# Windowed attention on one core: the mask and the softmax denominators move onto TensorE

## The chip, the core and the metric

The kernel runs on 1 of the 8 cores of one Trainium2 chip. The metric is the device time of one execution in microseconds (us). A core has five engines that run their own instruction streams and meet at semaphores: TensorE (PE in the rows, with its weight loads as PEld), VectorE (DVE), ScalarE (ACT), GpSimd (POOL) and SyncE (SP), which here only issues DMAs.

## The reference, cut to what matters

Input x is 8 sequences of 512 tokens with 128 numbers each. First comes one multi-query attention with layer norms, then six layers, each of them windowed attention and a feed-forward part, then a layer norm and the residual. The part that the change touches, per layer and head (16 heads of 64, windows of 32 queries that look at 64 keys: their own window and the one before):

```python
q = l2norm(q) * qs ; k = l2norm(k) * ksc          # then rotated by position
sim = einsum('bhwie,bhwje->bhwij', bq, bk2) * QK_SCALE
mask = (it < jb) | (it > jb + w) | (jb == -1)
sim = where(mask, -finfo.max, sim)
attn = softmax(sim, -1)
out = einsum('bhwij,bhwje->bhwie', attn, bv2)
```

The softmax is exp(sim - row maximum) divided by its sum over the 64 keys. Then follow `out @ Wo + x`, and `x + (a * gelu(gate)) @ W2 + b2` with a layer norm ahead of it.

## The kernel before, in words

The six layers run in `layers_stage`. A tile is 128 tokens, and a cycle of the loop takes two tiles (256 tokens, half a sequence), so there are 6 x 8 x 2 = 96 cycles. Work is pipelined across cycles: in one cycle the engines are at different tiles. The order of each engine is written out by hand in `CYCLE`; a token is a step and a tile, counted from the cycle's first tile (S:0, S:1; O:-2 is a tile of the cycle before). An engine does its steps strictly in this order, each behind its semaphore waits, so a late step holds up all behind it.

The steps of a tile, in the order of its data:

- XSa, XSd (ScalarE, GpSimd): the shifted input, split in a high and a low part.
- Pq, Pk, Pv (TensorE): six 128x512 matmuls each into the one PSUM tile `proj`. Pk and Pv may start only when the step before has been read out of it. Qq, Qk (ScalarE) square it; Cq, Ck (VectorE) multiply it by the cosine and sine tables (two instructions, by_cos and by_sin); Rq, Rk sum the squares; EV (ScalarE) copies v out to SBUF.
- IG and N (ScalarE, GpSimd): inverse norms; Aq, Ak, Mq, Mk (GpSimd): the two products added and scaled.
- Tq, Tk (TensorE): eight transposes; EQ, EK (ScalarE): copies to `qT`, `kT`.
- MK (ScalarE): copies the mask, 128x1024, into the PSUM tile `score`; S (TensorE): 64 small matmuls (64 rows by 32 columns of the array) add the scores on it.
- MX, SB (VectorE): row maximum and subtraction; EXP (ScalarE); RS (VectorE): sum over the keys and its reciprocal.
- X (TensorE): eight transposes of the exponentials; EX (ScalarE): the copy to `pT`.
- VM (SyncE): ten DMAs per tile lay v out by windows in `v_win`; V (TensorE): 64 small matmuls of pT with v_win; R (VectorE): V's result times the reciprocal, into `attn`.
- O (TensorE): eight transposes; EO (ScalarE): the copy; W: the product with Wo for both tiles; WX (VectorE) adds it to x.
- The feed-forward part, once per cycle for two tiles: XF, mean, XC, FSQ, var, FV, FP, spread, XM, XH, XL, GG, GEL (gelu, with a table load ahead of it and one behind), AA, AM, F4, XN.

PSUM holds `proj`, `score` and two ring tiles. The steps in `RINGS` take the two ring tiles in turn, in TensorE's order; `take()` makes a step wait until the reader of the tile's last user is done (`RELEASE`). At a change of layer the weights are split anew (`NQ`, `NT`, `NF`, `NL` in the code), in ordinary cycles nothing of this runs.

What orders the work around the change is these lists, and the waits in `step` of each engine:

## Time and profile before

| | us |
|---|---|
| median of 3 runs | 3841.8 (3834.81 to 3846.06) |
| the profiled execution, its own time | 3841.8 |
| its span, first to last instruction | 3840.0 |
| TensorE busy | 3533.7 (92% of the span) |
| TensorE weight loads busy | 2914.2 (76%) |
| VectorE busy | 2989.6 (78%) |
| ScalarE busy | 2672.1 (70%) |
| GpSimd busy | 2341.3 (61%) |

How to read it: the busy time of an engine is the union of its instructions' times. Matmuls are pipelined, a row of the timeline is as long as the step takes from its first start to its last end, and the next step may start before that end. The first fifth of the span is the first attention; the cycles of the layers run from about 796 us to 3795 us. The mean granted clock of TensorE over the span is 0.975 of its full speed.

### The profile page before, as it was taken

Reading aid. Unit: us, or ns where it says so; the run is one execution under the profiler, and the core shown is the slowest. Engines: PE = TensorE matmul, PEld = TensorE weight load, DVE = VectorE, ACT = ScalarE, POOL = GpSimd, SP = SyncE. Lnnn points to the kernel's source line nnn. Section 1 sums busy time; section 2 is a strip of 40 time slices with the busy share of each in tenths; the row PEclk is TensorE's granted clock in tenths of the full one; section 3 lists DMA queues with packets and bytes.
Section 4 is the critical chain, followed back from the end, with each engine's and each line's share of the span. In section 5 each row is a group of like instructions: output and inputs, shape, how many; then the busy total and the mean of one; then the engine's idle time right before and its main releaser. Section 6 shows DMA issues by size and latency. Waiting matters only on the chain. (4 is left out here: it accounts for less than half of the span.)

```text
span 3840.0 us, 161505 instructions
## 1 busy us (share of the span) xinstructions
PE 3533.7 (92%) x67306; PEld 2914.2 (76%) x67306; DVE 2989.6 (78%) x4277; ACT 2672.1 (70%) x4153; POOL 2341.3 (61%) x2770
## 2 busy tenths in 40 slices
PE   5888888589999999999999999999999999999995
PEld 3555555378888888888888887888888888788884
DVE  3445554588889888898888888888888888888884
ACT  2444444368777778877778877888777887788873
POOL 1010000567777777777777776777777777677762
PEclk9999999799999999999999999999999999999997
DMA  1000000132222232222322223222232222222222
GB/s 54 4 3 3 5 3 4 41 84 72 66 70 65 69 90 71 68 66 71 89 66 66 66 71 89 66 66 66 71 88 66 66 70 63 71 66 67 71 61 65
DMA packets 161765, 228.37 MB, mean 59 GB/s; under 512 B 42258, under 2 KB 60632, under 8 KB 161496
## 3 DMA queue, kind: packets, MB, share of 16 engines
q1 hardware_dynamic: 161624, 226.85, 22.4%
q8 instruction: 44, 0.72, 0.1%
q14 instruction: 97, 0.79, 0.1%
HBM read 21.00 MB, written 4.19 MB: 7 GB/s over the span
## 5 line engine op out<-in xcount | busy, mean ns | idle before, releaser
L1106 POOL TENSOR_TENSOR by_cos<-by_cos,by_sin 128x1024 f32<-128x1024 f32 x384 | 921.8, 2401 | 52.0 <-DVE by_sin L1464 52.0
L1112 POOL TENSOR_TENSOR by_cos<-by_cos,norms 128x1024 f32<-128x1024 f32 x384 | 724.4, 1909 | 1.5 <-issue 1.5
L1462 DVE TENSOR_TENSOR by_cos<-proj,turns 128x1024 f32<-128x1024 f32 x384 | 470.0, 1224 | 212.4 <-ACT squares L1358 211.8
L1184 PE MATMUL proj<-qkv_hi,xs_hib 128*128 128x512 f32 x1152 | 524.1, 455 | 59.7 <-DVE by_sin L1464 43.5
L1358 ACT ACTIVATE squares<-proj 128x1024 f32<-128x1024 f32 x384 | 392.6, 1022 | 195.1 <-PE proj L1186 184.6
L1338 ACT ACTIVATE vb<-proj 128x1024 f32<-128x1024 f32 x192 | 195.3, 1017 | 425.5 <-PE proj L1186 391.9
L1464 DVE TENSOR_TENSOR by_sin<-proj,turns 128x1024 f32<-128x1024 f32 x384 | 466.1, 1214 | 0.0
L1468 DVE TENSOR_REDUCE sumsb<-squares 128x16 f32<-128x1024 f32 x384 | 463.9, 1208 | 1.5 <-DVE w_lo L1523 1.5
L1186 PE MATMUL proj<-qkv_hi,xs_lob 128*128 128x512 f32 x1152 | 459.5, 399 | 0.0
L1185 PE MATMUL proj<-qkv_lo,xs_hib 128*128 128x512 f32 x1152 | 458.3, 398 | 0.0
L1193 PE MATMUL ring<-ident,by_cos 128*128 128x128 f32 x3072 | 406.6, 276 | 12.0 <-DVE b L1519 10.7
L657 DVE TENSOR_REDUCE a_row_max<-a_score 128x1 f32<-128x128 f32 (+3 forms) x512 | 238.6, 487 | 211.6 <-PE a_score L310 207.2
L1193 PEld LDWEIGHTS ring<-ident,by_cos 128*128 128x128 f32 x3072 | 353.1, 142 | 59.3 <-DVE attnb L1499 23.3
L1247 PE MATMUL ring<-attnT,wo 128*128 128x256 f32 x1536 | 349.1, 380 | 1.5 <-ACT attnT L1338 1.2
L1184 PEld LDWEIGHTS proj<-qkv_hi,xs_hib 128*128 128x128 f32 x1152 | 219.2, 190 | 145.5 <-DVE by_sin L1464 92.8
L1247 PEld LDWEIGHTS ring<-attnT,wo 128*128 128x128 f32 x1536 | 285.4, 191 | 37.2 <-issue 1.6
L1233 PE MATMUL ring<-v_win,pTb 64*32 64x64 f32 x24576 | 288.6, 228 | 16.0 <-DVE xT L1566 10.1
L1212 PE MATMUL score<-kTb,qTb 64*32 64x64 f32 x24576 | 286.0, 226 | 10.7 <-issue 10.7
L506 ACT ACTIVATE a_probs<-a_scoreT 128x512 f32<-128x512 f32 (+1 forms) x384 | 186.7, 532 | 146.3 <-PE a_scoreT L323 140.7
L1233 PEld LDWEIGHTS ring<-v_win,pTb 64*32 64x32 f32 x24576 | 257.4, 106 | 35.6 <-issue 33.9
L1212 PEld LDWEIGHTS score<-kTb,qTb 64*32 64x32 f32 x24576 | 256.6, 105 | 30.2 <-issue 13.3
L272 POOL TENSOR_TENSOR a_rstdb<-a_varb,minus_half 128x4 f32<-128x4 f32 x24 | 24.2, 1009 | 408.8 <-DVE a_varb L619 408.8
(173 smaller groups left out, 8180.1 us busy)
## 6 DMA issues: line engine op xcount, KB each, us to landing
v_win<-vb SPq DMA_DIRECT2D x1152, 128.0 KB, 2.4
v_win<-vb SPq DMA_DIRECT2D x768, 64.0 KB, 2.0
in_qkv<-L_ffn_Wqkv SPq DMA_DIRECT2D x12, 768.0 KB
wo<-L_ffn_Wo SPq DMA_DIRECT2D x6, 512.0 KB, 3.9
x_tok<-L_attn_x SPq DMA_DIRECT2D x8, 256.0 KB, 4.6
residual<-x_tok SPq DMA_DIRECT2D x8, 256.0 KB, 2.0
o_x<-residual SPq DMA_DIRECT2D x1, 2048.0 KB, 7.7
out<-o_x SPq DMA_DIRECT2D x8, 256.0 KB, 2.3
```

The lines of the kernel that those rows point to most:

```text
L1106: nc.gpsimd.tensor_tensor(both, both, by_sin[:, j, :], ALU.add).then_inc(e[f"{w_}_added"].sem, 1)
L1112: nc.gpsimd.tensor_tensor(heads, heads, inverse, ALU.mult).then_inc(e[f"{w_}_ready"].sem, 1)
L1184: nc.tensor.matmul(out, xs_hi[:, tile], qkv_hi[:, cols], start=True, stop=False)
L1185: nc.tensor.matmul(out, xs_hi[:, tile], qkv_lo[:, cols], start=False, stop=False)
L1186: last = nc.tensor.matmul(out, xs_lo[:, tile], qkv_hi[:, cols], start=False, stop=True)
L1193: last = nc.tensor.transpose(out[:, i * P:(i + 1) * P], by_cos[:, t % 2, j, i * P:(i + 1) * P], ident[:, :])
L1212: last = nc.tensor.matmul(score[queries, at:at + KEYS], qT[rows, t % 2, i, queries], keys, start=False, stop=True, skip_group_check=True)
L1233: last = nc.tensor.matmul(out[queries, at:at + DH], pT[rows, i, queries], v_win[rows, t % 2, n, i, :], start=True, stop=True)
L1247: last = nc.tensor.matmul(out[:, 0:HS], wo[:, i, :], attnT[:, i, :], start=(i == 0), stop=(i == PAIRS - 1))
L1462: nc.vector.tensor_tensor(of_heads(by_cos[:, t % 2, j, :]), heads, table(0), ALU.mult)
L1464: nc.vector.tensor_tensor(swapped, heads, table(1), ALU.mult).then_inc(e[f"{w_}_rotated"].sem, 1)
L1468: nc.vector.tensor_reduce(sums[:, t % 2, j, :, 0], squares[:, :].rearrange("p (h d) -> p h d", d=DH), AX.X, ALU.add).then_inc(e[f"{w_}_sum ...
```

## The change

Four parts, all in the six layers:

1. The mask is no longer copied into `score` by ScalarE (MK is gone). S itself begins with two matmuls of a bf16 identity with a 128x512 mask, one for each bank of `score`. Tiles with an odd number use the constant mask; for the even ones, where a sequence's first tile has another mask in its first 32 rows, SyncE copies 32 rows into `mask_now`, once per cycle, behind the v_win DMAs of VM:0.
2. The sum over the keys is no longer made by VectorE (RS is gone). v and v_win get a 65th column of ones, so V's output has the sum beside each head's 64 numbers.
3. 65 columns for 16 heads don't fit one PSUM tile. V writes its first half (heads of four pairs) into `score`, which SB has read by then, and the second into a ring tile. R works in halves: a reciprocal of 8 numbers per partition and a product of 512. S of the next tile waits until R's first half has read `score`. `pv_full`, `recip` and `attn` count twice per tile.
4. The orders of TensorE, ScalarE, VectorE and GpSimd are written anew.

```diff
--- before.py
+++ after.py
...
+VW = DH + 1
...
-LAST_COPIED = (("q_T", "k_T"), ("q_T", "k_T"))
+LAST_COPIED = (("q_T", "k_T"), ("k_T", "q_T"))
...
-    "Act": "XSa:2 XSa:3 EV:1 EQ:0 IG:1 XF EXP:-1 Qq:2 FSQ EK:0 EX:-1 MK:0 EO:-2 Qk:2 EV:2 EO:-1 EQ:1 Qq:3 IG:2 "
-    "MK:1 XH EXP:0 EK:1 Qk:3 GEL EX:0",
...
+    "Act": "XF XSa:2 EQ:0 EV:1 EO:-2 EXP:-1 Qq:2 IG:1 EX:-1 EK:0 FSQ Qk:2 XSa:3 EK:1 EV:2 EO:-1 IG:2 EQ:1 Qq:3 "
+    "XH EXP:0 EX:0 Qk:3 GEL",
...
-RELEASE = {"Tq": ("q_T", 1), "Tk": ("k_T", 1), "X": ("pT", 1), "V": ("attn", 1), "O": ("oT", 1), "W": ("x_mid", 1),
+RELEASE = {"Tq": ("q_T", 1), "Tk": ("k_T", 1), "X": ("pT", 1), "V": ("attn", 2), "O": ("oT", 1), "W": ("x_mid", 1),
...
-        **each("masked", "s_full", "row_max", "shifted", "exp", "denom", "recip", "pT_full", "pT", "pv_full", "attn"),
+        "masked": Events(sem("masked"), 16, LEAD + 1),
+        **each("s_full", "row_max", "shifted", "exp", "pT_full", "pT"),
+        **twice("pv_full", "recip", "attn"),
...
-        v = sb("vb", [P, TILES, 2, PAIRS, DH])
-        v_win = sb("v_win", [P, 2, WINDOWS, PAIRS, DH])
+        v = sb("vb", [P, TILES, 2, PAIRS, VW])
+        v_win = sb("v_win", [P, 2, WINDOWS, PAIRS, VW])
...
-        denom, recip = sb("denomb", [P, 2, H]), sb("recipb", [P, 2, H])
+        recip = sb("recipb", [P, 2, 2, HALF])
...
-                    wait_tile(sp, "pv_full", t - 2, when)
+                    wait_tile(sp, "pv_full", t - 2, when, 2)
...
+                    if t % PER == 0:
+                        base, p = when
+                        wait_tile(sp, "s_full", t - 2, when)
+                        sp.sem_inc(sp_ready, 1)
+                        mask = c["mask_first" if (p + t // PER) % HALVES == 0 else "mask_win"]
+                        sp.dma_start(c["mask_now"][0:WINDOW, :], mask[0:WINDOW, :]).then_inc(e["masked"].sem, 16)
...
                 elif kind == "S":
-                    wait_tile(pe, "masked", t, when)
+                    if t % PER == 0:
+                        base, p = when
+                        pe.wait_ge(e["masked"].sem, e["masked"].at((p + t // PER) * 16 + 16, base))
+                    wait_tile(pe, "attn", t - 1, when)
                     first, second = LAST_COPIED[t % PER]
                     wait_tile(pe, first, t, when)
                     wait_tile(pe, second, t, when)
-                    pe.sem_inc(ready, 1)
+                    mask = c["mask_win" if t % PER else "mask_now"]
+                    for a in range(2):
+                        nc.tensor.matmul(score[:, a * 512:a * 512 + 512], ident_bf[:, :], mask[:, :], start=True, stop=True)
                     for i in range(PAIRS):
...
                 elif kind == "V":
                     wait_moved(pe, t, when)
-                    out = take(token, kind, t, when, new)
+                    wait_tile(pe, "shifted", t, when)
+                    second = take(token, kind, t, when, new)
                     wait_tile(pe, "pT", t, when)
                     pe.sem_inc(ready, 1)
-                    for i in range(PAIRS):
-                        for n in range(WINDOWS):
-                            queries = slice(n * WINDOW, (n + 1) * WINDOW)
-                            for a in range(2):
-                                rows = slice(a * KEYS, (a + 1) * KEYS)
-                                at = a * 512 + i * DH
-                                last = nc.tensor.matmul(out[queries, at:at + DH], pT[rows, i, queries],
-                                                        v_win[rows, t % 2, n, i, :], start=True, stop=True)
-                    last.then_inc(e["pv_full"].sem, 1)
+                    for half, out in ((0, score), (1, second)):
+                        for i in range(HALF):
+                            for n in range(WINDOWS):
+                                queries = slice(n * WINDOW, (n + 1) * WINDOW)
+                                for a in range(2):
+                                    rows = slice(a * KEYS, (a + 1) * KEYS)
+                                    at = a * 512 + i * VW
+                                    last = nc.tensor.matmul(out[queries, at:at + VW], pT[rows, half * HALF + i, queries],
+                                                            v_win[rows, t % 2, n, half * HALF + i, :], start=True, stop=True)
+                        last.then_inc(e["pv_full"].sem, 1)
                 elif kind == "O":
                     out = take(token, kind, t, when, new)
-                    wait_tile(pe, "attn", t, when)
+                    wait_tile(pe, "attn", t, when, 2)
...
-            for a in range(2):
-                last = nc.tensor.matmul(score[:, a * 512:a * 512 + 512], ident_bf[:, :], c["mask_win"][:, :],
-                                        start=True, stop=True)
-            last.then_inc(written, 1)
...
-                elif kind == "MK":
-                    mask = c["mask_first" if where(b, p, t)[1] == 0 else "mask_win"]
-                    wait_tile(act, "shifted", t - 1, when)
-                    copy(score[:, :].rearrange("p (a k) -> p a k", a=2),
-                         mask[:, :].unsqueeze(1).broadcast_to([P, 2, 512])).then_inc(e["masked"].sem, 1)
...
                 elif kind == "EX":
-                    wait_tile(act, "pv_full", t - 1, when)
+                    wait_tile(act, "pv_full", t - 1, when, 2)
...
-                elif kind == "RS":
-                    wait_tile(dve, "exp", t, when)
-                    nc.vector.tensor_reduce(denom[:, t % 2, :], probs[:, :, :, :].rearrange("p i a k -> p (i a) k"),
-                                            AX.X, ALU.add).then_inc(e["denom"].sem, 1)
-                    wait_tile(dve, "denom", t, when)
-                    nc.vector.reciprocal(recip[:, t % 2, :], denom[:, t % 2, :]).then_inc(e["recip"].sem, 1)
                 elif kind == "R":
-                    weighted = ring[SLOT[f"V:{in_cycle('V', t)}"]][:, :].rearrange("p (a i d) -> p a i d", a=2, d=DH)
-                    inverse = recip[:, t % 2, :].rearrange("p (i a) -> p a i", a=2)
-                    wait_tile(dve, "recip", t, when)
-                    wait_tile(dve, "oT_full", t - 1, when)
-                    wait_tile(dve, "pv_full", t, when)
-                    nc.vector.tensor_tensor(attn[:, :, :, :].rearrange("p i a d -> p a i d"), weighted,
-                                            inverse.unsqueeze(3).broadcast_to([P, 2, PAIRS, DH]),
-                                            ALU.mult).then_inc(e["attn"].sem, 1)
+                    for half in range(2):
+                        weighted = (score if half == 0 else ring[SLOT[f"V:{in_cycle('V', t)}"]])[:, :]\
+                            .rearrange("p (a n) -> p a n", a=2)[:, :, 0:HALF * VW].rearrange("p a (i d) -> p a i d", d=VW)
+                        if half == 0:
+                            wait_tile(dve, "oT_full", t - 1, when)
+                        wait_tile(dve, "pv_full", t, when, half + 1)
+                        nc.vector.reciprocal(recip[:, half, :, :], weighted[:, :, :, DH]).then_inc(e["recip"].sem, 1)
+                        wait_tile(dve, "recip", t, when, half + 1)
+                        nc.vector.tensor_tensor(attn[:, half * HALF:(half + 1) * HALF, :, :].rearrange("p i a d -> p a i d"),
+                                                weighted[:, :, :, 0:DH],
+                                                recip[:, half, :, :].unsqueeze(3).broadcast_to([P, 2, HALF, DH]),
+                                                ALU.mult).then_inc(e["attn"].sem, 1)
...
+            "mask_now": sb("mask_now", [P, 512], BF16),
```

The order on TensorE, in an ordinary cycle, from the mean step to the third v projection. Names: by_cos feeds the transposes Tq and Tk, probs X, attnb O, v_win V, kTb S; proj<- is a projection, f_rstdb is spread, fsqb is var. Before:

```order
L1257 MATMUL ring0<-xfb,mean_of 128x256 [waits xf]
L1193 MATMUL ring1<-ident,by_cos 128x128 [waits k_ready,attn]
...
L1219 MATMUL ring0<-ident,probs 128x128 [waits exp]
...
L1240 MATMUL ring1<-ident,attnb 128x128 [waits attn,k_T]
...
L1184 MATMUL proj<-qkv_hi,xs_hib 128x512 [waits q_rotated]
...
L1263 MATMUL ring0<-mean_of,fsqb 128x1 [waits f_square,pT]
...
L1233 MATMUL ring1<-v_win,pTb 32x64 [waits pT,v_moved1,oT]
L1233 MATMUL ring1<-v_win,pTb 32x64 x63
L1212 MATMUL score<-kTb,qTb 32x64 [waits k_T,masked,q_T]
L1212 MATMUL score<-kTb,qTb 32x64 x63
L1270 MATMUL ring0<-ident,f_rstdb 128x128 [waits f_rstd]
...
L1184 MATMUL proj<-qkv_hi,xs_hib 128x512 [waits k_rotated]
```

and after:

```order
L1271 MATMUL ring0<-xfb,mean_of 128x256 [waits xf]
...
L1231 MATMUL ring1<-ident,probs 128x128 [waits exp]
...
L1200 MATMUL ring0<-ident,by_cos 128x128 [waits k_ready]
...
L1247 MATMUL score<-v_win,pTb 32x65 [waits pT,v_moved1,shifted]
L1247 MATMUL score<-v_win,pTb 32x65 x31
L1247 MATMUL ring1<-v_win,pTb 32x65 x32
L1191 MATMUL proj<-qkv_hi,xs_hib 128x512 [waits q_rotated]
...
L1277 MATMUL ring0<-mean_of,fsqb 128x1 [waits f_square,k_T]
...
L1213 MATMUL score<-mask_now,ident_bf 128x512 [waits k_T,q_T,attn]
L1213 MATMUL score<-mask_now,ident_bf 128x512
L1224 MATMUL score<-kTb,qTb 32x64 x64
...
L1191 MATMUL proj<-qkv_hi,xs_hib 128x512 [waits k_rotated]
```

V:-1 now stands between Tk:0 and Pk:2, and between Pk:2 and Pv:2 stand var, the masks with S:0, Tk:1 and spread.

The order on ScalarE from the gelu to the copy of v (vb) at the turn of the cycle. qTb is EQ, pTb is EX, xfb is XF, xsb and xs_hib are XSa. Before:

```order
L1434 ACT_TABLE_LOAD
L1434 ACTIVATE hidden<-ring,b 128x256 x2
L1434 ACTIVATE hidden<-ring,b 85x256
L1436 ACT_TABLE_LOAD
L1436 ACTIVATE exp_table<-minus_half 128x1
L1338 ACTIVATE pTb<-ring 128x1024
L1338 ACTIVATE xsb<-xT 64x128 x2
...
L1338 ACTIVATE xsb<-xT 64x128 x2
...
L1338 ACTIVATE vb<-proj 128x8x2x64
...
L1338 ACTIVATE qTb<-ring 128x1024
```

and after:

```order
L1439 ACT_TABLE_LOAD
L1439 ACTIVATE hidden<-ring,b 128x256 x2
L1439 ACTIVATE hidden<-ring,b 85x256
L1441 ACT_TABLE_LOAD
L1441 ACTIVATE exp_table<-minus_half 128x1
...
L1348 ACTIVATE xfb<-xT 64x256
...
L1348 ACTIVATE xsb<-xT 64x128 x2
...
L1348 ACTIVATE xs_hib<-xsb 128x128
L1348 ACTIVATE qTb<-ring 128x1024
...
L1348 ACTIVATE vb<-proj 128x8x2x64
```

EX and one XSa are no longer between the gelu and the copies; XF is, and EQ now stands ahead of the copy of v.

The order on VectorE at the tile of the cycle before (RS:-1 and R:-1), with the semaphores waited for. Before:

```order
L1489 TENSOR_REDUCE denomb<-probs 128x16 [waits exp]
L1492 RECIPROCAL recipb<-denomb 128x16 [waits denom]
L1548 TENSOR_SCALAR f_varb<-ring 128x2 [waits var_full]
L1462 TENSOR_TENSOR by_cos<-proj,turns 128x1024 [waits k_square,k_added,k_T_full]
L1464 TENSOR_TENSOR by_sin<-proj,turns 128x16x2x32
L1499 TENSOR_TENSOR attnb<-ring,recipb 128x2x8x64 [waits pv_full,oT_full,recip]
```

and after:

```order
L1472 TENSOR_REDUCE sumsb<-squares 128x16 [waits q_square,norm]
...
L1498 RECIPROCAL recipb<-score 128x8 [waits pv_full]
L1500 TENSOR_TENSOR attnb<-score,recipb 128x2x4x64 [waits recip]
...
L1498 RECIPROCAL recipb<-ring 128x8 [waits pv_full]
L1500 TENSOR_TENSOR attnb<-ring,recipb 128x2x4x64 [waits recip]
L1550 TENSOR_SCALAR f_varb<-ring 128x2 [waits var_full]
L1466 TENSOR_TENSOR by_cos<-proj,turns 128x1024 [waits k_square,k_added,k_T_full]
```

The sum over the keys is gone from here, and R stands ahead of f_varb and Ck:2 instead of behind them, in two halves.

## Rows read from the trace of the kernel before

**Rows 1.** Busy time per engine, 600 us inside the layers, from windows
```profile
2000.00:2600.00 600.00, 581.29 (x12553) 501.12 (x12552) 519.11 (x618) 471.21 (x699) 444.79 (x534) 0.99 0.27 71
```

**Rows 2.** Mean subtraction, once per cycle, all its runs, from its line
```profile
L1544 DVE TENSOR_TENSOR xcb<-xfb,ring x96: 409/421/423, 796.4 to 3795.2; 128x256 f32<-128x256 f32 x96
```

**Rows 3.** TensorE, one cycle, from timeline: start, length, step, idle before
```profile
2087.39 0.39 PE L1186 MATMUL proj<-qkv_hi,xs_lob 128*128 128x512 f32 x1
2087.62 0.59 PE L1257 MATMUL ring<-xfb,mean_of 128*128 128x256 f32 x2
2088.12 1.09 PE L1193 MATMUL ring<-ident,by_cos 128*128 128x128 f32 x8
2089.05 1.04 PE L1219 MATMUL ring<-ident,probs 128*128 128x128 f32 x8
2090.39 1.09 PE L1240 MATMUL ring<-ident,attnb 128*128 128x128 f32 x8 [0.30 <-ACT kTb L1338]
2091.49 0.50 PE L1184 MATMUL proj<-qkv_hi,xs_hib 128*128 128x512 f32 x1
...
2093.42 1.48 PE L1233 MATMUL ring<-v_win,pTb 64*32 64x64 f32 x128
2094.82 1.47 PE L1212 MATMUL score<-kTb,qTb 64*32 64x64 f32 x128
2096.22 0.43 PE L1270 MATMUL ring<-ident,f_rstdb 128*128 128x128 f32 x2
2096.81 0.50 PE L1184 MATMUL proj<-qkv_hi,xs_hib 128*128 128x512 f32 x1 [0.16 <-DVE by_sin L1464]
...
2099.20 1.04 PE L1193 MATMUL ring<-ident,by_cos 128*128 128x128 f32 x8
2099.99 0.48 PE L1184 MATMUL proj<-qkv_hi,xs_hib 128*128 128x512 f32 x1
...
2108.13 0.27 PE L1281 MATMUL ring<-xn_hib,w_lo 128*128 128x256 f32 x1
2108.33 1.48 PE L1212 MATMUL score<-kTb,qTb 64*32 64x64 f32 x128
...
2110.79 0.28 PE L1281 MATMUL ring<-xn_hib,w_lo 128*128 128x256 f32 x1
2111.04 1.09 PE L1219 MATMUL ring<-ident,probs 128*128 128x128 f32 x8
...
2118.54 0.59 PE L1257 MATMUL ring<-xfb,mean_of 128*128 128x256 f32 x2
```

**Rows 4.** ScalarE, the same cycle, from timeline
```profile
2090.23 1.02 ACT L1338 ACTIVATE pTb<-ring 128x1024 f32<-128x1024 f32 x1
2091.14 1.04 ACT L1338 ACTIVATE score<-mask_win 128x1024 f32<-128x1024 bf16 x1
...
2093.24 1.03 ACT L1358 ACTIVATE squares<-proj 128x1024 f32<-128x1024 f32 x1
...
2109.79 1.19 ACT L1434 ACTIVATE hidden<-ring,b 128x256 f32<-128x256 f32 x3
...
2112.41 1.01 ACT L1338 ACTIVATE pTb<-ring 128x1024 f32<-128x1024 f32 x1
...
2115.06 1.00 ACT L1338 ACTIVATE vb<-proj 128x1024 f32<-128x1024 f32 x1
...
2117.08 0.84 ACT L1338 ACTIVATE xfb<-xT 64x256 f32 x2
```

**Rows 5.** ScalarE at the gelu line: who ended its idle time
```profile
  PE ring L1281: 7.2, 3
```

**Rows 6.** VectorE, the same cycle, from timeline
```profile
2088.25 0.42 DVE L1544 TENSOR_TENSOR xcb<-xfb,ring 128x256 f32<-128x256 f32 x1 [0.18 <-PE ring L1257]
...
2093.72 0.25 DVE L1492 RECIPROCAL recipb<-denomb 128x16 f32<-128x16 f32 x1
```

**Rows 7.** DMA issues of SyncE, the same cycle, from timeline
```profile
2090.76 1.87 SPq L1053 DMA_DIRECT2D v_win<-vb  x3
```

More of the change, by code:

```diff
@@ L95, in _ @@
                 rows = slice(n * WINDOW, (n + 1) * WINDOW)
-                for mask in ("mask_win", "mask_first"):
+                for mask in ("mask_win", "mask_first", "mask_now"):
                     sp.dma_start(c[mask][rows, :], c["mask_win"][0:WINDOW, :]).then_inc(spread, 16)
             sp.wait_ge(loaded, 16 * B)
-            sp.wait_ge(spread, 16 * 2 * (P // WINDOW - 1))
+            sp.wait_ge(spread, 16 * 3 * (P // WINDOW - 1))
         @block.vector
@@ L777 @@
 ROOT_SCALE = 16.0
-LAST_COPIED = (("q_T", "k_T"), ("q_T", "k_T"))
+LAST_COPIED = (("q_T", "k_T"), ("k_T", "q_T"))
 LAG = 2
 CYCLE = {
-    "PE": "Tq:0 V:-2 Pq:2 mean Tk:0 X:-1 O:-2 Pk:2 var V:-1 S:0 spread Pv:2 O:-1 Tq:1 Pq:3 Tk:1 W:-1 Pk:3 GG "
-    "S:1 AA X:0 Pv:3 F4",
-    "Act": "XSa:2 XSa:3 EV:1 EQ:0 IG:1 XF EXP:-1 Qq:2 FSQ EK:0 EX:-1 MK:0 EO:-2 Qk:2 EV:2 EO:-1 EQ:1 Qq:3 IG:2 "
-    "MK:1 XH EXP:0 EK:1 Qk:3 GEL EX:0",
-    "DVE": "R:-2 XC Cq:2 Rq:2 RS:-1 FV Ck:2 R:-1 XM Rk:2 MX:0 SB:0 Cq:3 Rq:3 RS:0 WX:-1 Ck:3 AM Rk:3 XN MX:1 "
-    "SB:1",
-    "Pool": "Mq:0 XSd:2 N:1 Ak:1 Aq:2 FP Mq:1 Mk:1 XSd:3 Ak:2 XL N:2 Aq:3 Mk:2",
+    "PE": "Pq:2 mean X:-1 Tk:0 V:-1 Pk:2 var S:0 Tk:1 spread Pv:2 O:-1 Tq:1 Pq:3 W:-1 X:0 Pk:3 V:0 GG S:1 AA "
+    "Tq:2 Pv:3 O:0 F4",
+    "Act": "XF XSa:2 EQ:0 EV:1 EO:-2 EXP:-1 Qq:2 IG:1 EX:-1 EK:0 FSQ Qk:2 XSa:3 EK:1 EV:2 EO:-1 IG:2 EQ:1 Qq:3 "
+    "XH EXP:0 EX:0 Qk:3 GEL",
+    "DVE": "XC Cq:2 Rq:2 R:-1 FV Ck:2 XM Rk:2 MX:0 SB:0 Cq:3 Rq:3 WX:-1 R:0 Ck:3 AM MX:1 SB:1 Rk:3 XN",
+    "Pool": "Ak:1 XSd:2 N:1 Mk:1 FP Mq:1 XSd:3 Aq:2 Ak:2 N:2 Mk:2 XL Mq:2 Aq:3",
     "SP": "VM:0 VM:1",
@@ L962, in layers_stage @@
         p_w1_lo = sem("p_w1_lo")
-        written = sem("s_written")
         p_turns = sem("p_turns")
@@ L1436, in step @@
                     nc.scalar.activation(exp_table[:, :], c["minus_half"][:, 0:1], ACT.Exp)
-            act.wait_ge(written, 1)
             run(act, "Act", step)
```

## The prediction

> **What bounds the kernel now.** I read the busy times of a stretch inside the layers first: in 600 us TensorE is busy 581, VectorE 519, ScalarE 471, at a granted clock of 0.99 of the 2.4 GHz level [rows 1]. TensorE is the engine to account for. The mean subtraction runs once a cycle, 96 times, from 796.4 to 3795.2 [rows 2], so a cycle takes (3795.2 - 796.4)/95 = 31.57 us on average. The timeline of TensorE shows an ordinary one: 2087.62 to 2118.54, 30.92 us [rows 3]. The rest, (31.57 - 30.92) x 96 = 62 us, falls in the cycles at a change of layer.
>
> The reader is to see in the timeline that steps abut. A group of transposes "ends" 0.16 after the next group starts (2088.12 + 1.09 against 2089.05 is 0.16; before a projection the overlap is 0.25: 2099.20 + 1.04 against 2099.99). Whatever is less than that is waiting. It is 0.30 + 0.16 = 0.46 at the O step of 2090.39, which waits for a ScalarE copy; 0.26 at the projection behind it (no overlap instead of 0.25); 0.16 + 0.25 = 0.41 at the projection of 2096.81, which waits for VectorE; 0.07 at 2088.12 and 0.13 at 2111.04 [rows 3]. In sum 1.33 us. So 30.92 is 29.59 us of matmul work and 1.33 us of waits, and waits are all that a lighter ScalarE or VectorE can return: 1.33 x 96 = 128 us at the very most.
>
> **The change part by part.** *Mask by matmul.* ScalarE loses the MK copy, 1.04 us, twice a cycle [rows 4]. TensorE gains two 128x512 matmuls per S, four per cycle. The nearest row is a 512-column projection matmul: 2087.39 to the next start at 2087.62, 0.23 us [rows 3]. 4 x 0.23 = 0.92 us per cycle, on the engine that has no room. Bounds: 0.12 each if bf16 streams at half that price, 0.43 each at the 1.2 GHz level (the start-up stretch); the stage is at the upper level, so I take 0.23. The Trainium skill ("TensorE: Matmul & The Clock Gate", Back-to-back issue gap) gives about 131 ns per 512-column matmul in a sustained stream of loads and matmuls; by it the four would be 0.52 us, 38 us less over the layers. The row shows 0.23 for loads and matmuls in a stream, and I stay with it.
>
> *Denominators by matmul.* VectorE loses RS per tile; R becomes two halves with a reciprocal each. A half: reciprocal 0.25 at most (that is for 16 numbers, now 8) [rows 6], a pause of 0.1, and 512 elements a partition, between 0.42 (256 of them) and 0.84 [rows 6]; I take 0.69, so about 1.0 us a half. V multiplies 65 columns for 64: if time goes with columns 1.4 x 1/64 = 0.02 a tile, which I cost at nothing. VectorE and ScalarE both end lighter, and as said this is worth only the waits it removes.
>
> *One more switch of shape.* Before, V:-1 and S:0 stood together; now V:-1, S:0, V:0 and S:1 are four separate islands of 64x32 matmuls where there were three. An entry costs the overlap: 2108.13 + 0.27 against 2108.33 is 0.07 instead of 0.16 [rows 3], so +0.09 a cycle. The row agrees in kind with the Trainium skill ("TensorEngine Tiling (Array Packing)", Key Properties): changing the tiling mode drains the engine.
>
> TensorE's work after: 29.59 + 0.92 + 0.09 = 30.60 us. That alone is 0.32 below today's cycle, if not a single wait were left.
>
> *The waits in the new order.* The five old ones go, since what caused them moved. I place the steps anew with lengths of the rows and ask of each wait whether its cover is long enough. Two are not.
>
> (a) X:-1 to V:-1. Only Tk:0 stands between. TensorE reaches V after 0.88 + 0.97 = 1.85 us (a group of transposes is 1.04 - 0.16; the second has the entry). V needs EX, ScalarE's copy of what X wrote: X 1.04, copy 1.02 [rows 3, 4], two hand-overs of about 0.06 (the mean step ends at 2088.21, VectorE starts at 2088.25 [rows 3, 6]): 2.18 us. Wait 0.33.
>
> (b) Pk:2 to Pv:2. A projection may follow the last only when ScalarE has squared and VectorE has rotated it: 2091.49 to 2096.81, 5.32 us start to start, with squares at 2093.24 [rows 3, 4]. Between them now stand var, the masks, S:0, Tk:1 and spread: 1.84 (2091.49 to 2093.42 less the entry) + 0.46 + 0.09 + 1.40 (2094.82 to 2096.22) + 1.01 (ten transposes: 0.79 for eight before a projection, 2099.20 to 2099.99, and 0.22) = 4.80 [rows 3]. Wait 0.52.
>
> S:0 now also waits for R:-1's first half, behind Cq:2 and Rq:2 on VectorE. Counted from Pq:2 that half ends near 7.4 (squares 1.75, Cq with both products 3.4, Rq 1.1, reciprocal and product 1.0), and TensorE is at S:0 at 1.91 + 2.18 + 1.42 + 1.84 = 7.35. It is tight, but a delay under 0.5 there lies inside wait (b) and costs nothing. Queued behind S:0 are Tk:1 and spread, for which EK and XM wait; both have over a microsecond. The second S has V's second half and GG as cover, 0.7 + 1.1 against 1.0.
>
> ScalarE at the turn of the cycle: F4 needs EQ:0, which stands behind GEL, XF and XSa:2. From the first gelu to the copy after it is 2.62 (2109.79 to 2112.41), XF 0.86, XSa (2.65 - 0.91)/2 = 0.87 and the copy 1.02 [rows 4]: 5.4 us. The table load ahead of the gelu isn't held by GG: in three cases ScalarE's idle time at this line ended with GG itself [rows 5], after the load. So EQ:0 ends 1.3 + 5.4 = 6.7 after GG starts, and TensorE comes to F4 after 7.35. No wait, with 0.6 to spare; if the load were held, 1.28 more and a wait of 0.6.
>
> *SyncE.* The mask copy is the eleventh DMA behind ten v_win issues, which take 6.3 us (three take 1.87 [rows 7]). They start when S:1 ends, some 5.6 before Pq:2, so the mask lands by about 3.5, and S:0 is at 7.4. Nothing; without that cover S:0 would wait what it is late.
>
> **Sum.** 30.60 + 0.33 + 0.52 = 31.45 us a cycle, +0.53 on 30.92; x 96 = +51 us. The 62 us at changes of layer I leave: lighter engines may return up to 20 of them, and XN, on which X:-1 now hangs directly, stands behind the weight splits, up to 15 more. The stage before and the output are untouched. 3840.0 + 51 = 3891; the profiled run's own time is 3841.8, 1.8 above its span and itself the median of the three. Forecast 3890 us. Its own range: 0.3 either way on the cycle, 3860 to 3920.
>
> **Rivals.**
> 1. *The relief wins.* No wait is left: 30.60 a cycle, -0.32 x 96 = -31 us, 3811. For it: ScalarE sheds 2 us and VectorE 1.5 a cycle, and the waits of today are on exactly these two. Against: waits (a) and (b) are made of latencies that nothing shortens. It decides from 30.8 a cycle on. Chance 0.18.
> 2. *A draw.* Cheaper masks or a cheaper change of layer take back what the waits cost: 30.9 a cycle, about 3842. 0.10.
> 3. *The score bank becomes the bound.* It now holds S, the row maximum, the subtraction, V's first half and R, one after the other. If R's halves cost 1.5 instead of 1.0 (a read of the banks behind TensorE's writes, Rq late), S:0 comes 0.5 beyond the cover of (b) and more waits follow: +0.5 to +1.0 a cycle on mine, 3940 to 3985. No row shows such a half. 0.12.
> 4. *65 columns are dear.* V's outputs start every 260 bytes instead of 256. If V grew by a fifth of its 1.48 [rows 3], 0.6 a cycle, +57 us: 3947. No row speaks for or against. The Trainium skill ("PSUM — Partial Sum Buffer", Specifications) says that lines are 8 bytes and that patterns that are not contiguous slow matmuls; every other block now begins in the middle of a line. 0.10.
>
> The forecast has 0.50. Within 0.3% (11.5 us) is what a measurement of this kernel can't tell from no change. Faster by more: rival 1 and a part of 2, 0.20. Same: 0.11. Slower: the rest, 0.69. The range reaches from between rivals 1 and 2 up to the lower end of 3: 3822 to 3945.
>
> **What the profile after would show.** Cycle near 31.45. TensorE idle ahead of V:-1 on ScalarE's pT copy (0.3) and ahead of Pv:2 on by_sin (0.5 with the overlap); a step (a) or (b) missing there refutes it. Mask matmuls 0.23 apart; V no longer than 1.5; R's halves 1.0 each; no wait at F4. ScalarE busy some 2 us less a cycle. I am wrong if the cycle is at or under 30.9, or if its waits stand in front of S.

## The result, and the profile after

The changed kernel takes 3903.7 us (median of 4 runs, 3892.7 to 3905.6), the kernel before in the same comparison 3842.4 (4 runs, 3834.8 to 3846.1). The ratio is 1.0152, 95% interval 1.0140 to 1.0166: slower by 1.5%. The forecast was 3890, its range 3822 to 3945. The profiled execution takes 3896.5, 54.7 more than the profiled one of before.

The same views as of before, of the changed kernel. First the busy time of each engine in the same 600 us (columns as in [rows 1]: PE, PEld, DVE, ACT, POOL, then the granted clock), the mean subtraction with all its runs, and the lines of the table of waits over these 600 us that belong to the two places that the prediction names (total us, times, longest):

```profile
2000.00:2600.00 600.00, 579.11 (x12543) 497.59 (x12581) 477.69 (x650) 438.67 (x652) 436.01 (x522) 1.00 0.28 72
...
L1546 DVE TENSOR_TENSOR xcb<-xfb,ring x96: 409/421/423, 794.1 to 3848.8; 128x256 f32<-128x256 f32 x96
...
PE score L1247 <- ACT pTb L1348: 8.6, 17, 0.6
...
PE proj L1191 <- DVE by_sin L1468: 4.0, 18, 0.2
```

VectorE is busy 41 us less and ScalarE 33 us less in 600, as planned, and TensorE as long as ever. The mean cycle is (3848.8 - 794.1)/95 = 32.15 us against 31.57 [rows 2]. Two waits stand in the table, 17 or 18 times in some 19 cycles: V's on the pT copy, and the projection's on by_sin. The old wait of the O step on a ScalarE copy [rows 3] has no line any more.

Now TensorE from one Pq:2 to the next, then the ScalarE copy and the VectorE steps between them:

```profile
2041.94 0.58 PE L1191 MATMUL proj<-qkv_hi,xs_hib 128*128 128x512 f32 x1
...
2043.96 1.04 PE L1231 MATMUL ring<-ident,probs 128*128 128x128 f32 x8
...
2046.37 0.80 PE L1247 MATMUL score<-v_win,pTb 64*32 64x65 f32 x60 [0.51 <-ACT pTb L1348]
...
2047.78 0.50 PE L1191 MATMUL proj<-qkv_hi,xs_hib 128*128 128x512 f32 x1
...
2049.28 0.50 PE L1277 MATMUL ring<-mean_of,fsqb 128*128 128x1 f32 x4
2049.86 0.38 PE L1213 MATMUL score<-mask_now,ident_bf 128*128 128x512 bf16 x1
...
2052.50 0.38 PE L1284 MATMUL ring<-ident,f_rstdb 128*128 128x128 f32 x2
2053.11 0.50 PE L1191 MATMUL proj<-qkv_hi,xs_hib 128*128 128x512 f32 x1 [0.22 <-DVE by_sin L1468]
...
2063.57 0.80 PE L1247 MATMUL score<-v_win,pTb 64*32 64x65 f32 x60
...
2064.99 0.38 PE L1293 MATMUL ring<-xn_hib,w_hi 128*128 128x256 f32 x1
...
2066.69 1.48 PE L1224 MATMUL score<-kTb,qTb 64*32 64x64 f32 x128
...
2072.43 1.46 PE L1302 MATMUL ring<-hidden,w 128*128 128x256 f32 x6
2073.54 0.58 PE L1191 MATMUL proj<-qkv_hi,xs_hib 128*128 128x512 f32 x1
...
2045.09 1.03 ACT L1348 ACTIVATE pTb<-ring 128x1024 f32<-128x1024 f32 x1
...
2064.78 1.28 ACT L1439 ACT_TABLE_LOAD   x1
2066.35 1.20 ACT L1439 ACTIVATE hidden<-ring,b 128x256 f32<-128x256 f32 x3 [0.29 <-PE ring L1295]
...
2048.24 0.20 DVE L1498 RECIPROCAL recipb<-score 128x8 f32<-128x8 f32 x1
2048.48 0.69 DVE L1500 TENSOR_TENSOR attnb<-score,recipb 128x512 f32<-128x512 f32 x1
2049.08 0.20 DVE L1498 RECIPROCAL recipb<-ring 128x8 f32<-128x8 f32 x1
...
2051.84 1.21 DVE L1468 TENSOR_TENSOR by_sin<-proj,turns 128x1024 f32<-128x1024 f32 x1
```

An ordinary cycle is 2073.54 - 2041.94 = 31.60 us, against 30.92 [rows 3]. It is best read in three windows, cut at the projections. Each of the first two holds one chain "project, square, rotate", which nothing in these kernels shortens; it took 5.32 in the kernel before [rows 3], and that is the floor of a window, whatever else TensorE does in it (to within 0.05: one window below comes to 5.27). This row of the kernel before is the missing start of its first window:

```profile
2086.12 0.50 PE L1184 MATMUL proj<-qkv_hi,xs_hib 128*128 128x512 f32 x1
```

| us | Pq:2 to Pk:2 | Pk:2 to Pv:2 | the rest | cycle |
|---|---|---|---|---|
| before | 5.37 | 5.32 | 20.23 | 30.92 |
| after | 5.84 | 5.33 | 20.43 | 31.60 |

The second window stood on its floor and still does, although the masks of S:0 are now in it. The first, which was near its floor, lies 0.5 above it: that is the wait ahead of V:-1. The rest has grown by 0.2: the masks of S:1 (0.43, as measured below), less the waits that went. (Medians over several cycles differ from these by up to 0.05.)

### The profile page after: what moved, and what is told of

The parts are those of the page before. It is cut to its first block and busy times, and to the rows that moved or that the text cites. A ratio compares the mean times of both kernels' runs of the same rounds, so it can differ in the third digit from the quotient of the medians.

```text
span 3894.7 us, 163162 instructions
## 1 busy us (share of the span) xinstructions
PE 3566.9 (92%) x67496; PEld 2931.4 (75%) x67688; DVE 2811.4 (72%) x4469; ACT 2537.6 (65%) x3961; POOL 2337.3 (60%) x2770
## 5 line engine op out<-in xcount | busy, mean ns | idle before, releaser
L1119 POOL TENSOR_TENSOR by_cos<-by_cos,norms 128x1024 f32<-128x1024 f32 x384 | 736.4, 1918 | 27.6
L1097 POOL TENSOR_TENSOR newton_b<-norms 128x32 f32<-128x32 f32 x384 | 94.0, 245 | 541.4 <-ACT norms L1379 526.2
L1348 ACT ACTIVATE pTb<-ring 128x1024 f32<-128x1024 f32 x192 | 197.6, 1029 | 212.3 <-PE ring L1231 206.2
L1348 ACT ACTIVATE kTb<-ring 128x1024 f32<-128x1024 f32 x192 | 196.9, 1025 | 148.6 <-PE ring L1200 148.6
```

Source lines behind the costliest of these rows:

```text
L1119: nc.gpsimd.tensor_tensor(heads, heads, inverse, ALU.mult).then_inc(e[f"{w_}_ready"].sem, 1)
L1348: return nc.scalar.activation(out, in_, ACT.Copy)
```

## The experiments

Ten kernels. All ratios are against the kernel before, in the same comparison. "Mean cycle" is the span of the 96 mean subtractions over 95, "ordinary" the median within a layer.

### What a mask matmul costs, and where

Each mask matmul of one S is issued a second time, first in S:0, then in S:1. The scores come out the same.

```
-                    for a in range(2):
+                    for a in (0, 1, 0, 1) if t % PER == 0 else (0, 1):      # even: S:0
+                    for a in (0, 1, 0, 1) if t % PER == 1 else (0, 1):      # odd: S:1
```

> The changed kernel, with the two mask matmuls of S issued twice for the even tiles (S:0) alone, 96 times two more 128x512 matmuls. My theory: a cycle is the time from Pq:2 to Pk:2 plus the time from Pk:2 to Pv:2, each at least 5.32 us whatever stands between, plus the rest; S:0 stands in the second of these windows, where 0.47 us are waited. So the added 0.44 us disappear in that wait: cycle 31.60 to 31.65 us, time within 0.2% of the changed kernel's 3902. Rival: TensorE is simply full and every matmul added counts: cycle 32.04, +42 us.

Measured: 3901.6 us (3898.4 to 3903.2), ratio 1.0169 (1.0148 to 1.0191); ordinary cycle 31.60, not a hundredth more. TensorE in the second window of this kernel:

```profile
2055.89 0.50 PE L1191 MATMUL proj<-qkv_hi,xs_hib 128*128 128x512 f32 x1
...
2057.97 0.81 PE L1213 MATMUL score<-mask_now,ident_bf 128*128 128x512 bf16 x3
2058.70 1.48 PE L1224 MATMUL score<-kTb,qTb 64*32 64x64 f32 x128
...
2061.21 0.50 PE L1191 MATMUL proj<-qkv_hi,xs_hib 128*128 128x512 f32 x1
```

The masks take more room (one record of four is missing), the row of the projection has lost its idle time, and the window is 2061.21 - 2055.89 = 5.32 as before. Two more mask matmuls fit into the wait of this window for nothing.

> The same for the odd tiles (S:1) alone, which stand in the rest of the cycle. My theory: all of it counts, 2 x 0.22 = 0.44 us, cycle 32.04, +42 us on the changed kernel's 3902, 3944. The rival that every matmul counts says the same here, and differs at the even tiles. By the 0.13 us of a sustained 512-column matmul it would be +0.26 a cycle, 3927.

Measured: 3929.8 us (3927.8 to 3934.6), ratio 1.0243 (1.0220 to 1.0267). The ordinary cycle is 32.03, +0.43 as expected. The time rose by 26 us on the changed kernel, not by 42 (28 on the kernel with S:0's masks doubled): the mean cycle, (3883.9 - 797.5)/95, is 32.49, +0.33, so the cycles at a change of layer took back some 10 us. In the trace, V:0 to S:1:

```profile
2050.41 0.81 PE L1247 MATMUL score<-v_win,pTb 64*32 64x65 f32 x60
...
2053.96 1.48 PE L1224 MATMUL score<-kTb,qTb 64*32 64x64 f32 x128
```

From V:0 to S:1 it is 3.55, and 3.12 in the changed kernel: 0.43 for two matmuls, 0.215 each. The trace thus stays far from the 131 ns in a sustained stream that the Trainium skill gives ("TensorE: Matmul & The Clock Gate", Back-to-back issue gap): the four masks are 0.86 us of TensorE's time a cycle.

### What the relief of ScalarE and VectorE is worth

ScalarE gets a dummy copy of the size of MK, VectorE a dummy sum and a reciprocal of the size of RS and its reciprocal, twice a cycle each. Nothing reads them.

```
+                elif kind == "DM":
+                    copy(spare[:, :]..., ident[:, :].unsqueeze(1).broadcast_to([P, PAIRS, P]))
...
+                elif kind == "DR":
+                    nc.vector.tensor_reduce(spare16[:, 0, :], turns[...], AX.X, ALU.add)
+                    nc.vector.reciprocal(spare16[:, 1, :], ones[:, 0:H])
```

> The changed kernel, with the work that was taken off ScalarE and VectorE put back as work that nobody reads: twice a cycle a 128x1024 copy on ScalarE (1.03 us) and a sum over 1024 elements with a reciprocal of 16 (1.21 and 0.25 us) on VectorE, at places where the engine waits for 1.6 us or more. My theory: the relief was worth nothing, so taking it back costs nothing: cycle 31.60, time within 0.3% of 3902. Rival: the lighter engines had been what kept the loss small; then the time rises by one us a cycle or more, above 3990.

Measured: 3909.1 us (3903.6 to 3911.4), ratio 1.0190 (1.0167 to 1.0212); ordinary cycles of 31.60 and 31.68. Some 2 us of work a cycle on ScalarE and 2.9 on VectorE, put back at places where the engine waited, cost 5 us against the changed kernel and 7 us against the kernel with S:0's masks doubled, which ran in the same comparison and has the changed kernel's cycle; the mean cycle, (3856.2 - 794.9)/95 = 32.22, says 7 too. The lighter engines are worth next to nothing in the new order, since its two waits are latencies and not queues. What the sum over the keys costs at its old place, or saves in the old order, no run shows: the denominators alone, in the order of before, were not tried.

### The masks alone, in the old order

The kernel before, with only the masks moved: MK goes, the mask matmuls and the mask copy of SyncE come; order, V and the denominators are those of before.

```
-    ... EX:-1 MK:0 EO:-2 ...  / -    "MK:1 XH EXP:0 ...
+    ... EX:-1 EO:-2 ...       / +    "XH EXP:0 ...
+                    mask = c["mask_win" if t % PER else "mask_now"]
+                    for a in range(2):
+                        nc.tensor.matmul(score[:, a * 512:a * 512 + 512], ident_bf[:, :], mask[:, :], ...)
```

> The kernel before, order and all, with one part of the change: the masks are matmuls at the head of S, and the two copies of ScalarE are gone. The sum over the keys stays on VectorE. By my theory S:0 stands between Pk:2 and Pv:2, where 0.41 us are waited, and costs about 0.1; S:1 stands in the rest and costs 0.55 less the 0.13 waited at X:0. Cycle 31.45 (31.3 to 31.6), time 3893 (3880 to 3910): the masks alone make nearly the whole loss of 60. Rival: the masks cost little and the loss is the new order with its wait ahead of V:-1; then this kernel is within 15 us of 3842.

Measured: 3864.3 us (3862.9 to 3876.7), ratio 1.0081 (1.0053 to 1.0109), against 3893 expected: a miss. TensorE at the projections and at S:0's masks in one cycle, then the weight loads of these masks:

```profile
2034.03 0.50 PE L1191 MATMUL proj<-qkv_hi,xs_hib 128*128 128x512 f32 x1
...
2039.30 0.50 PE L1191 MATMUL proj<-qkv_hi,xs_hib 128*128 128x512 f32 x1
...
2041.25 1.48 PE L1245 MATMUL ring<-v_win,pTb 64*32 64x64 f32 x128
2042.95 0.38 PE L1213 MATMUL score<-mask_now,ident_bf 128*128 128x512 bf16 x1 [0.22 <-issue]
...
2044.86 0.48 PE L1191 MATMUL proj<-qkv_hi,xs_hib 128*128 128x512 f32 x1
...
2065.33 0.50 PE L1191 MATMUL proj<-qkv_hi,xs_hib 128*128 128x512 f32 x1
...
2042.70 0.13 PEld L1213 LDWEIGHTS score<-mask_now,ident_bf 128*128 128x128 bf16 x2
```

The windows are 5.27, 5.56 and 20.47, the cycle 31.30: +0.38 on before. The masks of S:0 have the 0.41 of waiting ahead of Pv:2 as cover in the old order too [rows 3], and still cost 0.24. The 0.22 of idle time in their row is no wait: one mask matmul of the two has no record (the weight loads have both), and the first load starts at 2042.70, 1.45 after V:-1, when V has taken its 1.40. In every second cycle the masks come some 0.1 later, since there SyncE's copy into `mask_now` is what they wait for last (in the whole run 44 times, once for 2.7). The masks of S:1 lengthen the rest by 0.24, not by 0.43, since a wait went with them: from S:1 to X:0 it is 2.57 (2056.81 to 2059.38), and 2.71 before [rows 3]. The first window gives 0.1 back. I had charged 0.1 for S:0 and 0.42 for S:1, 0.52 in sum where 0.38 came. The mean cycle, (3816.6 - 790.2)/95 = 31.86, is +0.29, so the changes of layer took back another 9 us. So the masks alone, with the copy by DMA that they need, cost some 0.3 to 0.4 of the 0.6 to 0.7 us a cycle that the whole change costs, 26 us of the 61 by the medians. The other 35 are what the new order adds, with V and R in halves.

### The wait ahead of V:-1

The copy of pT is cut in two, so that V's first half can start on the first half of it.

```
-                    copy(pT[:, :, :], ring[...][:, :]...).then_inc(e["pT"].sem, 1)
+                    for half in range(2):
+                        at = half * HALF * P
+                        copy(pT[:, half * HALF:(half + 1) * HALF, :], ring[...][:, at:at + HALF * P]...)\
+                            .then_inc(e["pT"].sem, 1)
...
+                        if half:
+                            wait_tile(pe, "pT", t, when, 2)
+                            pe.sem_inc(ready, 1)
```

> The changed kernel, with EX split: ScalarE copies the transposed exponentials in two halves of 512, and V's first 32 matmuls wait for the first half alone. In the changed kernel V:-1 starts 2.41 us after X:-1 and waits 0.66 for that copy, which makes the time from Pq:2 to Pk:2 5.84 us instead of the 5.32 that this pair needs at least. My theory: the first half is there 0.4 us sooner, Pq:2 to Pk:2 falls to about 5.4, the cycle to 31.2 (31.1 to 31.4), the time by 30 to 45 us on 3902: 3865. Rival: the wait in front of V isn't what holds the cycle (the rotation for Pk:2 would be late anyway, or the second half stalls TensorE by as much); then it stays at 31.6 and 3902.

Measured: 3901.3 us (3897.0 to 3905.7), ratio 1.0167 (1.0141 to 1.0193), ordinary cycle 31.80, but the mean cycle, (3848.5 - 794.0)/95 = 32.15, that of the changed kernel. V:-1 was no sooner. TensorE, and the two halves of the copy:

```profile
1988.49 0.85 PE L1250 MATMUL score<-v_win,pTb 64*32 64x65 f32 x64 [0.55 <-ACT pTb L1351]
...
1987.17 1.08 ACT L1351 ACTIVATE pTb<-ring 128x512 f32<-128x512 f32 x2
```

V starts at 1988.49, 0.24 after both halves of the copy are done (1987.17 + 1.08), not after the first. The experiment was flawed: the tile of the ring that V's second half writes is X:-1's own, it comes free when the whole pT is copied, and the program asked for it ahead of V's first half. The next kernel asks for it ahead of the second half only:

```
-                    second = take(token, kind, t, when, new)
-                    for half, out in ((0, score), (1, second)):
+                    for half in range(2):
+                        out = take(token, kind, t, when, new) if half else score
```

> The changed kernel, with the copy pT of EX in two halves, as in the run before it (pT_in_halves). There the ring tile that the second half of V:-1 writes was X:-1's own, taken ahead of V's first half, and it comes free only when the whole pT is copied: V waited for both halves. Now V's first half, which writes the score banks, waits for the first half of pT alone, and the ring tile is taken only ahead of the second half. Theory (the wait ahead of V:-1 is the latency X, copy, hand-over, and it is the excess of the first window over its floor): the first half of the copy is out about 0.45 us sooner, so V:-1 starts about 2.0 after X:-1 instead of 2.42, the window Pq:2 to Pk:2 falls from 5.84 to about 5.4, and the cycle from 31.60 to 31.15 to 31.3 (a little is lost to one more wait in the middle of V, twice a cycle): 3855 to 3875 us. Rival (what holds Pk:2 is not V but the squares and the rotation of Pq:2, the wait only moves from V to Pk:2): V starts sooner, Pk:2 does not, the cycle stays at 31.5 or more and the time at 3895 or more.

Measured: 3871.4 us (3868.1 to 3876.9), ratio 1.0086 (1.0062 to 1.0110); the mean cycle is (3824.7 - 793.3)/95 = 31.91, the ordinary one 31.39. TensorE in the first window, and the copy:

```profile
2035.14 0.58 PE L1191 MATMUL proj<-qkv_hi,xs_hib 128*128 128x512 f32 x1
...
2037.15 1.04 PE L1231 MATMUL ring<-ident,probs 128*128 128x128 f32 x8
...
2039.03 0.85 PE L1250 MATMUL score<-v_win,pTb 64*32 64x65 f32 x64
2039.78 0.85 PE L1250 MATMUL ring<-v_win,pTb 64*32 64x65 f32 x64
2040.56 0.50 PE L1191 MATMUL proj<-qkv_hi,xs_hib 128*128 128x512 f32 x1
...
2038.29 1.09 ACT L1351 ACTIVATE pTb<-ring 128x512 f32<-128x512 f32 x2
```

V:-1 starts 1.88 after X:-1 with no idle time ahead of it (0.53 sooner, of it some 0.43 by the half copy and 0.11 by a shorter hand-over, see below), the window Pq:2 to Pk:2 falls to 5.42 (2035.14 to 2040.56), and the time falls by 32 us (25 by the ratios). The cycle ended a tenth above my range and the time in it: V, in two parts with a wait between, takes 1.53 (2039.03 to 2040.56) instead of 1.41, and V:0, which gains nothing, grows by 0.2. So the wait on the pT copy was most of the 35 us that the new order added to the masks, and V, not the squares, held Pk:2. The kernel is still slower than before by 0.9%.

### Refilling the old order

If waits (a) and (b) are gaps, the old order's gap ahead of O might be filled as well. In the first of two trials, on the kernel before, Tq:0 moves from the head of the cycle into the first window; in the second MK:0 stands ahead of Qk:2 besides.

```
-    "PE": "Tq:0 V:-2 Pq:2 mean Tk:0 X:-1 O:-2 Pk:2 ...
+    "PE": "V:-2 Pq:2 mean Tq:0 X:-1 Tk:0 O:-2 Pk:2 ...
-    "Act": "XSa:2 XSa:3 EV:1 EQ:0 IG:1 XF EXP:-1 Qq:2 FSQ EK:0 EX:-1 MK:0 EO:-2 Qk:2 ...
+    "Act": "XSa:2 XSa:3 EV:1 IG:1 XF EXP:-1 Qq:2 EQ:0 EX:-1 FSQ EK:0 EO:-2 Qk:2 MK:0 ...   # second: MK:0 Qk:2
```

> The kernel before, arithmetic unchanged, with two steps moved: Tq:0 (0.9 us of transposes) goes from ahead of Pq:2 to behind the mean step, into the time from Pq:2 to Pk:2, of which TensorE waits 0.7 in the kernel before; V:-2 goes ahead of Pq:2 directly and Tk:0 behind X:-1; ScalarE copies in the new order and does MK:0 behind Qk:2. By the theory of the two windows (each at least 5.32 us, the rest of the cycle is work) a step moved from the rest into a window with a wait is free: the rest falls by 0.9, the window grows from 5.33 to about 5.8 (Tk:0 must wait for EQ:0 and O:-2 for EX:-1), cycle 30.5 (30.3 to 30.9), time about 3800 against 3838. Rival: the moved copies come late one after the other, and the window grows by more than 0.9; then it is slower than before.

Measured: 3906.6 us (3903.2 to 3911.4), ratio 1.0181 (1.0155 to 1.0207), against 3800 expected. TensorE of this kernel:

```profile
2050.14 0.50 PE L1184 MATMUL proj<-qkv_hi,xs_hib 128*128 128x512 f32 x1
...
2053.10 1.09 PE L1193 MATMUL ring<-ident,by_cos 128*128 128x128 f32 x8 [0.86 <-DVE attnb L1499]
...
2055.36 1.09 PE L1193 MATMUL ring<-ident,by_cos 128*128 128x128 f32 x8 [0.30 <-ACT qTb L1338]
...
2057.13 0.48 PE L1184 MATMUL proj<-qkv_hi,xs_hib 128*128 128x512 f32 x1
```

Tq:0 waits 0.86 for its tile of the ring, which V:-2 holds until VectorE has read it, and Tk:0 waits 0.30 for EQ:0. The window grows to 6.99. The rest does shrink as hoped (the cycle is 31.68), but a step is not free to move just because its operands are ready: the buffer it writes has an owner.

> The same, with ScalarE's mask copy MK:0 left ahead of Qk:2. It ends some 0.5 us after the projection Pk:2 is done, so the squares, the rotation and Pv:2 come 0.4 later, and S:0 comes earlier by as much: the time from Pk:2 to Pv:2 is 5.6 to 5.8, cycle and time a little above those of the other placement, by 0.1 to 0.4 us a cycle, 10 to 35 us.

Measured: 3949.7 us (3947.5 to 3951.7), ratio 1.0287 (1.0262 to 1.0313): worse again by 43 us, more than the 10 to 35 expected. The mask copy ahead of the squares delays the rotation, the chain that sets the window: Pk:2 to Pv:2 is 5.77 (2080.16 to 2085.93), with 0.62 idle for by_sin ahead of Pv:2, and 5.42 in the first trial (2057.13 to 2062.55).

### The new order with the masks on ScalarE

The order and the denominators of the change, with MK:0 and MK:1 copied by ScalarE. Part of the computation is lost in these two kernels: V's first half writes the same banks between, and as far as I can tell that keeps part of the copied masks from the scores. First MK:1 stands behind GEL, then ahead of it.

```
-    "... FSQ Qk:2 XSa:3 ... XH EXP:0 EX:0 Qk:3 GEL",
+    "... FSQ Qk:2 MK:0 XSa:3 ... XH EXP:0 EX:0 Qk:3 GEL MK:1",       # then: Qk:3 MK:1 GEL
```

> The changed kernel's order, with the denominators by matmul, but the masks copied by ScalarE again (MK:0 behind Qk:2, MK:1 behind GEL), no mask matmuls: the part of the change that moves the steps, without the part that moves the masks. Theory (the two masks of S:0 cost nothing on TensorE since they lie in the wait ahead of Pv:2, those of S:1 cost 0.43; and a copy into the score banks can begin only when R:-1 has read them, about when S:0 starts now): S:0 comes some 0.9 later than now, of which the wait ahead of Pv:2 covers what the two mask matmuls leave, 0.47 and 0.43, so Pv:2 comes about as late or up to 0.5 later; S:1 gains 0.43 and waits for MK:1 in turn by up to 1.0. Cycle 31.6 to 32.5, 3900 to 3990 us: the new order needs the masks on TensorE. Rival (the mask matmuls are what the change costs and the order is sound): the cycle falls by 0.4 to 0.9, to 30.7 to 31.2, 3815 to 3865 us.

Measured: 4486.9 us (4486.2 to 4491.0), ratio 1.1690 (1.1665 to 1.1716), far outside either expectation: I had put MK:1 behind a gelu that waits for GG, and S:1 waited 3.8 us for it in every cycle, as here:

```profile
2057.33 2.05 PE L1213 MATMUL score<-kTb,qTb 64*32 64x64 f32 x128 [3.81 <-ACT score L1341]
```

> As the run before it (masks copied by ScalarE in the new order), but MK:1 stands ahead of GEL instead of behind it. There S:1 waited 3.8 us for MK:1, which stood behind the table load and the gelu, and the gelu itself waits for GG: the place of MK:1 was at fault, not the order. What is left out of the computation is the same as there: V's first half opens the score banks that the copied masks lie in, so that the masks don't all reach the scores; instructions, sizes and waits are as told. Theory (the new order needs the masks on TensorE): MK:0 still makes S:0 1.46 later than in the changed kernel and Pv:2 1.0 later, as measured in that run; MK:1 can start when R:0's first half is done, 1.8 after V:0 starts, and ends 2.9 after it, about when S:1 would start anyway, so the second pair of masks is worth up to -0.3; the gelu, XF, XSa:2 and EQ:0 come 1.0 later, so F4 waits about 0.5. Cycle 31.60 + 1.0 - 0.3 + 0.5 = 32.8, 4000 to 4050 us. Rival (the order is sound and the mask matmuls are what the change costs): 31.2 or less, 3865 us or less.

Measured: 4128.9 us (4123.8 to 4132.6), ratio 1.0756 (1.0721 to 1.0790), above my 4000 to 4050 and on the theory's side of the rival. Two cycles in a row of this kernel, TensorE at S:0 and the transposes behind it, ScalarE's mask copy of the first, and the windows with the granted clock (last but two, after the busy times of PE, PEld, DVE, ACT, POOL):

```profile
2091.01 2.03 PE L1213 MATMUL score<-kTb,qTb 64*32 64x64 f32 x128 [1.85 <-ACT score L1341]
2092.98 1.80 PE L1194 MATMUL ring<-ident,by_cos 128*128 128x128 f32 x8
...
2125.76 1.47 PE L1213 MATMUL score<-kTb,qTb 64*32 64x64 f32 x128 [1.84 <-ACT score L1341]
2127.17 1.09 PE L1194 MATMUL ring<-ident,by_cos 128*128 128x128 f32 x8
...
2089.84 1.02 ACT L1341 ACTIVATE score<-mask_win 128x1024 f32<-128x1024 bf16 x1
...
2089.00:2091.00 2.00, 0.16 (x2) 0.10 (x2) 1.38 (x3) 2.00 (x3) 1.53 (x3) 1.00 0.00 0
2091.00:2094.00 3.00, 2.99 (x133) 2.83 (x134) 1.43 (x2) 0.70 (x3) 3.00 (x3) 0.51 0.00 0
...
2124.00:2127.00 3.00, 1.24 (x126) 1.27 (x128) 2.31 (x4) 2.46 (x5) 2.78 (x3) 1.00 0.00 0
```

S:0 waits 1.85 for MK:0, which can only begin when R:-1 has read the banks and the squares are done; F4 waits another 0.7 since the gelu and all behind it on ScalarE came a microsecond later. That makes 33.5 us, as the sum had it within 0.7. What no sum of mine had: in every second cycle the granted clock falls to 0.51, the 1.2 GHz level, behind that idle time, S:0 takes 2.03 for 1.47 and the transposes 1.80 for 1.09, and the cycle is 34.7. The new order depends on the masks being on TensorE: with the copies where they stand here it costs 7.6%, the masks alone 0.8%, both together 1.5%.

## Why the prediction held, and where it missed

By its own steps:

- *The mask matmuls*, 0.23 each: 0.215 by the run with those of S:1 twice. The term is 0.86 for 0.92. The prediction kept to the row of a projection and not to the 131 ns, and was right to: by the latter it would have said some 3850.
- *The relief is worth only the waits it removes*: held as far as tested. Put back where the engines waited, it cost 5 to 7 us.
- *R's halves*, 1.0 each: 0.20 + 0.69 with a pause between, 0.84 from half to half (2048.24 to 2049.08). S:0 had to wait for nothing: the first half ends at 2049.17, 7.23 after Pq:2 (7.4 predicted), and the first mask can't start before var is out, at about 2049.6.
- *65 columns cost nothing*: held. V:-1 to Pk:2 is 1.41 (2046.37 to 2047.78), and 1.40 with 64 columns [rows 3]. The slow-down of patterns that are not contiguous, which the Trainium skill names ("PSUM — Partial Sum Buffer", Specifications), does not show here, where each matmul writes one contiguous block of 260 bytes.
- *Wait (a)*, 0.33: this is the term that was mis-sized. By the prediction's own reckoning (V reached 1.85 after X) V came 2.41 after X instead of 2.18: wait 0.56. The trace shows which piece: X ends at 2045.00, the copy starts at 2045.09 and ends at 2046.12, V starts at 2046.37. The hand-over into ScalarE is 0.09, the one back to TensorE 0.25, where I had charged 0.06 twice, from a hand-over into VectorE. What the 0.25 goes with is told below this list.
- *Wait (b)*, 0.52: TensorE reached Pv:2 4.86 after Pk:2 (4.80 predicted) and it could start after 5.33: wait 0.47. Held.
- *The turn of the cycle*: gelu to F4 held in each number. The table load starts at 2064.78, ahead of GG's first matmul at 2064.99; EQ:0 ends 6.7 after GG starts and F4 starts at 7.44, no wait.
- *Mask copy by DMA*: no wait for it shows in the changed kernel. The copy is issued 6.8 us ahead of the masks there (2043.07 to 2049.86); with the masks alone in the old order it is 2.3 (2040.66 to 2042.95), and there waits do show.
- *Changes of layer*, 62 us left as they were: (32.15 - 31.60) x 96 = 53 us, 9 less. They take back part of whatever is added to the ordinary cycle: some 10 us in the run with S:1's masks doubled, too.

In sum the ordinary cycle is 31.45 predicted + 0.23 (a) - 0.05 (b) - 0.03 on the work = 31.60, and 0.15 x 96 = 14 us more than predicted, of which the changes of layer return 9. So the closeness of 3890 to 3903.7 (and to the profiled 3896.5) is owed in part to two misses of opposite sign. Of the rivals, the relief does not win (the dummy work cost 5 to 7 us), the draw needs 0.7 us a cycle that nothing returned, the score bank was in time, and V did not grow.

The way back to TensorE is not always 0.25, and the traces say what it goes with. This is the copy that the O step of the kernel before waits for (the O row is in [rows 3]):

```profile
2089.31 1.03 ACT L1338 ACTIVATE kTb<-ring 128x1024 f32<-128x1024 f32 x1
```

| from the end of the other engine's step to the first matmul | us | sequencer instructions between |
|---|---|---|
| by_sin (VectorE) to Pv:2, changed kernel: 2051.84 + 1.21 to 2053.11 | 0.06 | 0 |
| EK (ScalarE) to O, kernel before: 2089.31 + 1.03 to 2090.39 | 0.05 | 0 |
| MK:0 (ScalarE) to S:0, last kernel above: 2089.84 + 1.02 to 2091.01 | 0.15 | 1 |
| first half of the pT copy (0.60) to V:-1, second kernel with pT in halves: 2038.29 + 0.60 to 2039.03 | 0.14 | 1 |
| pT copy to V:-1, first kernel with pT in halves: 1987.17 + 1.08 to 1988.49 | 0.24 | 2 |
| pT copy to V:-1, changed kernel: 2045.09 + 1.03 to 2046.37 | 0.25 | 2 |

The last column counts what TensorE's sequencer (the part that issues to the engine and handles semaphores) does between the release and the first weight load: waits, increments, and the sum that makes a count to wait for. So it is not the engine that hands over (ScalarE gives 0.05 as well), nor the small matmuls alone (S and V have the same 64x32 form, at 0.15 and 0.25): the hand-over grows by some 0.1 for each such instruction. In the changed kernel V has two (at 2046.2 and 2046.3 in its trace): the wait for pT, asked for twice, for its data and for the ring tile of the second half; then its other waits with the increment `sem_inc(ready)`. With the ring tile taken later it has one. In Tq:0 of the first refilled order, plain transposes with one such instruction ahead, it is 0.13. Across these runs this fits every case, but no two kernels differ in this alone.

What stays open: whether V could do without any, since none of these kernels has that, and which step gives time back at a change of layer.
